# Sampling an image's edge columns with fewer taps and its last slice in both halves of the array; mixing with columns prepared two ahead

### Which function is being tuned?

```python
# layer 0: x + deform_conv(group_norm(x)); 3x3 taps, dilation 2, 2 groups
om = grouped_conv(x, offset_w, offset_b, DG)
off = om[:, :DG*2*KK].reshape(B, DG, KK, 2, Ho, Wo)
mask = sigmoid(om[:, DG*2*KK:]).reshape(B, DG, KK, Ho, Wo) * 2.0
py = off[:, :, :, 0] + (ky*DIL + grid_y)
px = off[:, :, :, 1] + (kx*DIL + grid_x)
val = bilinear_gather(xg, py, px) * mask[:, :, None]
out = einsum('bgckhw,ogck->bohw', val, w)
# layer 1: x + spectral_conv(group_norm(x)), weights complex, 128 x 128 x 32 x 32, twice
xf = rfft2(x, norm='forward')
top = einsum('bixy,ioxy->boxy', xf[:, :, :hm0, :hm1], w1)
bot = einsum('bixy,ioxy->boxy', xf[:, :, -hm0:, :hm1], w2)
out = irfft2(out_fft, s=(h, w), norm='forward')
```

### What does the change do?

The first patch of a row (j = 0) is sampled for the tap columns kx = 0 and 1 only, the last (j = 16) for kx = 1 and 2: 96 columns instead of 144. In the last slice, the second half of the array now holds the same rows of the image and samples patches 9 to 16 beside patches 0 to 8 in the first half: nine turns instead of 17, three groups instead of six, with ScalarE copying out three and VectorE the other three. For this VectorE also writes the last slice's weights into the second half, and two more DMAs load its patch. In layer 1 column 1 is turned and transformed between the first two mixes of column 0, and from then on the columns and spectra are prepared two ahead, with the transform behind `mix(y, 3)` instead of ahead of it. The hunks left out only follow with the counts that semaphores are waited for.

```diff
--- before.py
+++ after.py
@@ -156,7 +156,11 @@
 
         def patches_loaded(b, t):
 
-            return 288 * b + min(64 * (t // 2 + 1), 288) if t % 2 == 0 else 256 * b + 64 * (t // 2 + 1)
+            return (320 if t % 2 == 0 else 256) * b + 64 * (t // 2 + 1)
+
+        def sampled(b, t):
+
+            return PRIME + 51 * b + min(6 * t + 6, 51)
 
         def all_images(eng, step):
             with eng.Fori(0, B - 2) as b:
@@ -203,11 +207,12 @@
                 for c in range(max(t - 1, 0), min(t, NCH - 1) + 1):
                     sp.wait_ge(s_xs[c % 4], PRIME + 16 * (2 * b + c // 4 + 1))
                 sp.sem_inc(s_pass_sp, 1)
-                for h in range(1 if t == TILES - 1 else 2):
+                for h in range(2):
+                    at = 8 * t if t == TILES - 1 else 8 * t + 4 * h
                     for d in range(2):
                         dst = patch[t % 2][64 * h + d:64 * h + 64:2, 1 - d:NPATCH - d, :]
                         sp.dma_start(dst.rearrange("p j c -> p (j c)"),
-                                     xnt[8 * t + 4 * h:8 * t + 4 * h + 8].rearrange("w r k c -> (w r) (k c)")).then_inc(s_patch[t % 2], 16)
+                                     xnt[at:at + 8].rearrange("w r k c -> (w r) (k c)")).then_inc(s_patch[t % 2], 16)
 
             def store_turned(n, c):
 
...
@@ -301,9 +306,9 @@
 
                 k0 = 3 if t == TILES - 1 else 0
                 act.wait_ge(s_conv, PRIME + NCH * b + max(t - 1, 0))
-                for g in range(GROUPS):
+                for g in range(3 if t == TILES - 1 else GROUPS):
                     n = min(12, PC - 12 * g)
-                    act.wait_ge(s_smp, PRIME + 54 * b + 6 * t + g + 1)
+                    act.wait_ge(s_smp, PRIME + 51 * b + 6 * t + g + 1)
                     act.activation(val[t % 2][:, k0:, 0:4, 12 * g:12 * g + n],
                                    v_ps[0][g % 2][:, 0:432].rearrange("p (k r c) -> p k r c", r=4, c=12)[:, k0:, :, 0:n], ACT.Identity).then_inc(s_v0, 1)
 
...
@@ -444,9 +449,17 @@
 
             def lower_values(b, t):
                 dve.wait_ge(s_conv, PRIME + NCH * b + max(t - 1, 0))
+                if t == TILES - 1:
+                    for g in range(3):
+                        at = 12 * g + 36
+                        n = min(12, PC - at)
+                        dve.wait_ge(s_smp, PRIME + 51 * b + 6 * t + g + 1)
+                        dve.tensor_copy(val[t % 2][:, 3:, 0:4, at:at + n],
+                                        v_ps[1][g % 2][:, 0:432].rearrange("p (k r c) -> p k r c", r=4, c=12)[:, 3:, :, 0:n]).then_inc(s_v1, 1)
+                    return
                 for g in range(GROUPS):
                     n = min(12, PC - 12 * g)
-                    dve.wait_ge(s_smp, PRIME + 54 * b + 6 * t + g + 1)
+                    dve.wait_ge(s_smp, PRIME + 51 * b + 6 * t + g + 1)
                     dve.tensor_copy(val[t % 2][:, :, 4:8, 12 * g:12 * g + n],
                                     v_ps[1][g % 2][:, 0:432].rearrange("p (k r c) -> p k r c", r=4, c=12)[:, :, :, 0:n]).then_inc(s_v1, 1)
 
@@ -498,12 +511,12 @@
                         product(i, ky, 0, 0, ky, 2)
                     ins = product(i, ky, 2 - ky, 1, 0, 2)
                 if i > 0 and ky > 0:
-                    ins = product(i - 1, ky, 4 - ky, 0, 0, ky)
+                    for h in range(2 if i == NCH else 1):
+                        ins = product(i - 1, ky, 4 - ky, h, 0, ky)
                 ins.then_inc(s_out[ky], 1)
 
             def step(b, t, prep, ahead):
-                if t < NCH:
-                    lower_values(b, t)
+                lower_values(b, t)
                 if ahead and t == NCH:
                     moments(b + 2)
                 if ahead and 4 <= t < NCH:
@@ -586,22 +599,26 @@
                 pe.wait_ge(s_patch[t % 2], PRIME + patches_loaded(b, t))
                 last = t == TILES - 1
                 k0 = 12 if last else 0
-                for j in range(NPATCH):
-                    g, slot = j // 3, j % 3
+                for i in range(9 if last else NPATCH):
+                    g, slot = i // 3, i % 3
                     if slot == 0:
                         if g == 1 and mapped:
                             pe.wait_ge(s_cp, PRIME + 4 * (2 * b + 2 + t))
                             pe.wait_ge(s_sig, PRIME + 4 * (2 * b + 2 + t))
-                        pe.wait_ge(s_v0, PRIME + 54 * b + 6 * t + g - 1)
-                        if not last:
-                            pe.wait_ge(s_v1, PRIME + 48 * b + 6 * t + g - 1)
+                        pe.wait_ge(s_v0, PRIME + 51 * b + max(6 * t + g - 1, 0))
+                        pe.wait_ge(s_v1, PRIME + 51 * b + max(6 * t + g - 1, 0))
                         pe.sem_inc(s_pass_pe, 1)
-                    for h in range(1 if last else 2):
+                    for h in range(2):
+                        j = i + 9 * h if last else i
+                        if j == NPATCH:
+                            continue
                         for d in range(DG):
-                            out = v_ps[h][g % 2][CG * d:CG * (d + 1), 0:432].rearrange("p (r c) -> p r c", c=12)
-                            ins = pe.matmul(out[:, k0:, 4 * slot:4 * slot + 4], patch[t % 2][64 * h:64 * h + 64, j, CG * d:CG * (d + 1)],
-                                            samp[64 * h:64 * h + 64, d, k0:, 4 * j:4 * j + 4], start=True, stop=True)
-                    if slot == 2 or j == NPATCH - 1:
+                            out = v_ps[h][g % 2][CG * d:CG * (d + 1), 0:432].rearrange("p (y r c) -> p y r c", y=3, c=12)
+                            src = samp[64 * h:64 * h + 64, d].rearrange("p (y r) c -> p y r c", y=3)
+                            x0, x1 = 4 * (j == NPATCH - 1), 12 - 4 * (j == 0)
+                            ins = pe.matmul(out[:, k0 // 12:, x0:x1, 4 * slot:4 * slot + 4], patch[t % 2][64 * h:64 * h + 64, j, CG * d:CG * (d + 1)],
+                                            src[:, k0 // 12:, x0:x1, 4 * j:4 * j + 4], start=True, stop=True)
+                    if slot == 2 or i == NPATCH - 1:
                         ins.then_inc(s_smp, 1)
 
             def maps_tap(n, q, k):
...
@@ -1244,15 +1261,20 @@
             operand(0, 0)
             for y in range(KY):
                 operand(y, 1)
+                if y == 0:
+                    columns_copied(1)
+                elif y + 1 < KY:
+                    spectra_copied(y + 1)
                 mixed(y, 0)
+                if y == 0:
+                    spectra_copied(1)
                 operand(y, 2)
                 mixed(y, 1)
-                if y + 1 < KY:
-                    columns_copied(y + 1)
+                if y + 2 < KY:
+                    columns_copied(y + 2)
                 operand(y, 3)
                 mixed(y, 2)
                 if y + 1 < KY:
-                    spectra_copied(y + 1)
                     operand(y + 1, 0)
                 mixed(y, 3)
 
@@ -1289,10 +1311,10 @@
             def turn_columns(y):
 
                 for f in range(2):
-                    if y >= 2:
-                        pe.wait_ge(s_ce, NK * (y - 1) - 1 + f)
-                    elif y == 1:
-                        pe.wait_ge(s_fe, f + 1)
+                    if y >= 3:
+                        pe.wait_ge(s_ce, NK * (y - 2) - 1 + f)
+                    elif y >= 1:
+                        pe.wait_ge(s_fe, 2 * (y - 1) + f + 1)
                     for b in range(4 * f, 4 * f + 4):
                         ins = pe.transpose(y_ps[f][:, 128 * (b % 4):128 * (b % 4) + 128], slots[:, b, :, y], ident[:])
                     ins.then_inc(s_ft, 1)
...
@@ -1361,17 +1383,20 @@
                 mix(y, 0)
                 if y > 0:
                     turn_channels(y - 1)
+                else:
+                    turn_columns(1)
+                    transform_columns(1)
                 mix(y, 1)
                 if y > 0:
                     turn_modes(y - 1)
-                if y + 1 < KY:
-                    turn_columns(y + 1)
+                if y + 2 < KY:
+                    turn_columns(y + 2)
                 mix(y, 2)
                 if y > 0:
                     invert_rows(y - 1)
-                if y + 1 < KY:
-                    transform_columns(y + 1)
                 mix(y, 3)
+                if y + 2 < KY:
+                    transform_columns(y + 2)
             turn_channels(KY - 1)
             turn_modes(KY - 1)
             invert_rows(KY - 1)
```

More of the change, by code:

```diff
@@ L226, in step @@
             def step(b, t, prep, ahead):
-                sp.wait_ge(s_smp, PRIME + 54 * b + 6 * t + 6)
+                sp.wait_ge(s_smp, sampled(b, t))
                 sp.sem_inc(s_pass_sp, 1)
@@ L367, in step @@
                 upper_values(b, t)
-                act.wait_ge(s_smp, PRIME + 54 * b + 6 * t + 6)
+                act.wait_ge(s_smp, sampled(b, t))
                 if prep and t == 0:
@@ L665, in conv @@
                     pe.wait_ge(s_band, PRIME + NCH * b + m)
```

(16 more changed lines are left out.)

### What does the profiler show before the change?

How to read it: one execution, slowest core, us unless ns; L and a number is a source line. 1 busy time by engine, 2 the same in 40 slices (tenths; PEclk the granted TensorE clock), 3 DMA queues, 4 the chain that set the end, 5 groups by cost and what they waited for, 6 DMA issues and landing times. The chain is left out here.

```text
span 2262.4 us, 67603 instructions
## 1 busy us (share of the span) xinstructions
PE 2044.3 (90%) x28293; PEld 1609.1 (71%) x28293; DVE 1330.7 (59%) x2000; ACT 919.3 (41%) x1765; POOL 119.8 (5%) x98
## 2 busy tenths in 40 slices
PE   5799999999999999999999997987888777888888
PEld 2577677677677677677776775986676666677688
DVE  4686686686686686686685771663344334433434
ACT  2454544544544554554554543532222222222243
POOL 3100100100100100100010000000000000000000
PEclk9899999999999999999999999999999999998999
DMA  5253343343244244244243331749999999999988
GB/s 177 62 141 90 86 136 96 79 136 102 74 136 107 69 136 112 64 136 113 62 112 105 74 87 60 277 168 402 408 418 417 415 415 414 414 414 406 409 336 330
DMA packets 112645, 463.57 MB, mean 205 GB/s; under 512 B 12784, under 2 KB 46832, under 8 KB 63728
## 3 DMA queue, kind: packets, MB, share of 16 engines
q1 hardware_dynamic: 110064, 442.55, 56.2%
q0 software_dynamic: 2304, 16.78, 1.8%
HBM read 408.68 MB, written 50.59 MB: 203 GB/s over the span
## 5 line engine op out<-in xcount | busy, mean ns | idle before, releaser
L337 ACT ACTIVATE samp<-turn_ps 128x512 f32<-128x512 f32 x624 | 347.4, 597 | 243.7 <-PE turn_ps L656 243.6
L483 DVE TENSOR_TENSOR outer<-rowh,near 128x768 f32<-128x768 f32 (+1 forms) x448 | 348.7, 838 | 143.3 <-PE turn_ps L656 143.3
L1284 PE MATMUL l_ps<-pool,xin 128*16 128x128 f32 x8192 | 277.1, 281 | 128.1 <-DMA pool<-wspec 109.4
L656 PEld LDWEIGHTS turn_ps<-table_ident,outer 128*128 128x128 f32 x2496 | 288.7, 142 | 135.8 <-issue 103.5
L602 PE MATMUL v_ps<-samp,patch 64*64 64x144 f32 x9248 | 345.1, 286 | 27.3 <-DVE val L450 11.6
L307 ACT ACTIVATE val<-v_ps 128x432 f32<-128x432 f32 (+2 forms) x432 | 212.7, 499 | 374.2 <-PE v_ps L602 369.9
L602 PEld LDWEIGHTS v_ps<-samp,patch 64*64 64x64 f32 x9248 | 288.7, 133 | 87.3 <-issue 83.5
L656 PE MATMUL turn_ps<-table_ident,outer 128*128 128x128 f32 x2496 | 340.6, 275 | 4.9 <-ACT samp L337 4.6
L1284 PEld LDWEIGHTS l_ps<-pool,xin 128*16 128x16 f32 x8192 | 212.5, 99 | 177.0 <-DMA pool<-wspec 113.3
L450 DVE COPY val<-v_ps 128x432 f32<-128x432 f32 (+1 forms) x384 | 218.8, 581 | 97.6 <-PE v_ps L602 81.7
L672 PE MATMUL conv_ps<-val,wcv 128*128 128x384 f32 (+1 forms) x768 | 270.4, 433 | 0.0
(11 more groups left out here) (102 smaller groups left out, 2038.4 us busy)
## 6 DMA issues: line engine op xcount, KB each, us to landing
pool<-wspec SPq DMA_DIRECT2D x256, 1024.0 KB, 8.7
patch<-xn_scratch SPq DMA_DIRECT2D x272, 256.0 KB, 4.6
band<-x SPq DMA_DIRECT2D x64, 256.0 KB, 2.7
xn_scratch<-stage SPq DMA_DIRECT2D x64, 256.0 KB, 4.9
x_scratch<-band SPq DMA_DIRECT2D x64, 256.0 KB, 4.9
xin<-x_scratch SPq DMA_DIRECT2D x15, 1024.0 KB, 7.1
xraw<-x SPq DMA_DIRECT2D x7, 2048.0 KB, 8.3
pool<-x_scratch SPq DMA_DIRECT2D x12, 1024.0 KB, 9.0
```

Of the source, the lines that this page charges most:

```text
L337: act.activation(samp[:, :, 4 * k:4 * k + 4, 2 * (k % 3):2 * (k % 3) + W], turn_ps[bank(i, k)][:].rearrange("p (g r c) -> p g r c", g=DG, ...
L483: return dve.tensor_tensor(dst, rows[:, :, :, None].to_broadcast([128, n, WIN, WIN]), cols[:, :, None, :].to_broadcast([128, n, WIN, WIN]) ...
L656: ins = pe.transpose(turn_ps[bank(i, k)][:, 256 * g + 128 * j:256 * g + 128 * j + 128], src, ident[:])
L1284: ins = pe.matmul(m_ps[n % 2][32 * j:32 * j + 2 * B, q * C:(q + 1) * C], xs[n % 2][:, k, (1 - r) * B:(3 - r) * B], wt[:, k % (NB // 2), r, :],
```

### How long did it take before?

| | before |
|---|---|
| median of 3 runs | 2270.97 us (2261.84 to 2276.69) |
| profiled execution's own time | 2264.16 us |
| span of its trace | 2262.4 us |
| mean granted TensorE clock | 0.981 |
| TensorE matmul busy | 2044.3 us (90%) |
| VectorE busy | 1330.7 us (59%) |
| ScalarE busy | 919.3 us (41%) |

### What happened to the run time?

New time over old: 0.9834, so faster.

The kernel went from 2271.5 us (median of 6 runs, 2261.8 to 2276.7) to 2231.9 us (median of 6, 2229.9 to 2236.0): ratio 0.9834, 95% interval 0.9809 to 0.9860. That is 39.6 us less, where 23.7 us were forecast; the range of the prediction ended 5 us above the measured time.

What follows compares the result with a forecast made beforehand. The prediction took TensorE to bound layer 0 and the weight stream to bound mixing. It summed 10.5 + 13.8 - 1.6 = 22.7 us in layer 0 and 1 us in mixing: 2271 - 23.7, about 2247 us, range 2237 to 2259.

Steps and rivals of the forecast that it cites:

- 22.7 of them in layer 0: Layer 0, bounded by TensorE: 10.5 + 13.8 - 1.6 = 22.7 us earlier end.
- Edge patches, forecast 10.5 us: Layer 0 sampling: two patches in each of 8 slices of 8 images, 128 patches, save 10.5 us.
- The price of 0.082 us: Layer 0 sampling: saving per edge patch at 96 columns instead of 144, from 0.297 and 0.215 us a patch.
- The last slice in both halves of the array, forecast 13.8 us less 1.6 us for waiting: Layer 0: nine turns, 1.94 us instead of 3.66, 13.8 us over eight images; 0.2 us waiting allowed per image.
- The wait for the first copy: Layer 0, last slice: with three groups and two buffers TensorE waits a little, 0.2 us per image, 1.6 us.
- The step that failed in layer 0: Layer 0: what is added is three VectorE copies per image, some weights, and 1.6 us of TensorE waiting.
- The forecast's 0.297 us for a patch: Layer 0 sampling: a full slice's 5.05 us for 17 patches with 144 columns, taken as 0.297 us each.
- The forecast that the weight stream hides what mixing's new order takes away: Layer 1 mixing: weights set the pace and hide TensorE's waits; 1 us gained, 0 to 5 possible.
- the twelve of the forecast: Mixing: twelve profile slices read at 402 to 418 GB/s, as a sign that the weights set the pace.
- The forecast's way to the other side: Late VectorE copies (2 us per image), issue-limited edge patches, stream idle 10 us or more: about 2281 us; slower 0.04.

### Why the direction was right and the range too high

The forecast was 23.7 us, 22.7 of them in layer 0; the measured difference is 39.6 us, ratio 0.9834. Layer 0, where TensorE is busy almost without a break, gave 30.8 us of the 34.3 us between the two profiled executions, and most of that is what was forecast. One term had been left out of the sum, and one was too small.

1. Edge patches, forecast 10.5 us: right. A patch of 96 columns starts the next after 165 ns, one of 144 after 245 ns. With the edge patches alone sampling's busy time fell by 10.6 us and the kernel took 2258.4 us against 2268.8 (ratio 0.9961, 0.9946 to 0.9977). The price of 0.082 us was partly luck: it is the difference of two averages, 0.297 and 0.215 us, which both hold stalls and ends that the forecast did not set apart. These are nearly the same in both slices, 0.9 us of 5.05 and of 3.66, and so dropped out.
2. The last slice in both halves of the array, forecast 13.8 us less 1.6 us for waiting: right in sum. It fell from 3.66 to 2.07 us, 12.7 us over eight images. The wait for the first copy is there: the step into the last third of its patches takes 0.53 us instead of 0.165.
3. The step that failed in layer 0 is the one that listed what the change adds and takes away: it counted columns, copies and weights, and passed over the semaphore counts. It allowed 1.6 us more waiting; the idle time in front of the sampling matmuls fell by 7.4 us instead (27.3 to 19.9). Before, ScalarE made 54 copies an image and VectorE 48, so inside the loop over images TensorE's queue prepared two thresholds at the borders of the groups (270 register operations at L595, 276 at L597), the second one between the two waits. Since the last slice is shared, both engines count 51, one threshold does, and both waits stand in one instruction. The number that shows it: with equal counts alone, and nothing else of the change, this idle time fell by 6.4 us (27.3 to 20.9) at the same busy time, a full slice of the loop fell from 4.98 to 4.86 us, layer 0 ended 6.4 us earlier, and the kernel took 2258.7 us against 2268.8 (ratio 0.9957, 0.9944 to 0.9970). The last two images, whose thresholds are constants, did not change. The forecast's 0.297 us for a patch hid this: it is 0.245 us of matmuls plus a share of two stalls a slice and of its start and end.
4. The forecast that the weight stream hides what mixing's new order takes away, 1 us gained with 0 to 5 possible, was too small: with the new mixing alone the kernel took 2262.4 us against 2268.8 (ratio 0.9974, 0.9963 to 0.9984), 6.4 us less, with 3.6 to 8.4 in the interval. One trace was taken for the stage. Its 651.0 us from first to last mix was the shortest of four with the old order (to 655.3), against 648.0 and 649.0 with the new one. A stream of 402 to 418 GB/s (in eleven slices of the profile, not the twelve of the forecast) looked full; with the change the same slices read 411 to 418. With the old order the four mixes of a column were unevenly spaced (3.1 to 6.6 us from one to the next before, 4.8 to 5.3 with the new mixing alone), and the stream fell to 367 to 390 GB/s at the start of a column, where it holds 416 with the new one. Which part of the new order did this stays open.
5. The forecast's way to the other side did not come. VectorE was not 2 us late for the last slice, which took 2.07 us in all. Edge patches were not held back by the issuing of matmuls for four quarters of the array: they gave their 80 ns each. And the stream started mixing without a loss that lasts: the second mix began 7.6 instead of 3.4 us after the first, the eighth 36.2 instead of 36.1.

The parts add up: 10.4 us for the edge patches, 23.6 us for the last slice with its equal counts, and 6.4 us for mixing, by medians measured alone, make 40.4 us; together they gave 39.6. Each of these has an interval of 2 to 4 us to either side, so that the sum comes so close is partly luck. By the two profiled executions the surplus of layer 0 over its forecast is 8.1 us (30.8 against 22.7), of which the equal counts give 6.4.

The main cause of the measured outcome is thus less TensorE work in a stage that it bounds: sampling's busy time fell by 23.7 us, and layer 0 ended 30.8 us earlier. The surplus over the forecast is, as far as it is placed, the shorter waits that came with equal counts, 6.4 us of layer 0, and the new order of mixing, 6.4 us by the medians where 1 was forecast.

The stalls at patches 6 and 12 end with the copies that free the buffer, in the kernel before 0.28 and 0.30 us on top of the patch's 0.245, with the change 0.22 and 0.24, while most other steps of the slice stay at 0.245.

### What carries over to other kernels?

In a loop over a run-time index, look at what the queue of the bounding engine does between two waits: here thresholds that grew by different amounts cost a register operation each, and padding the smaller count to equality was worth 6.4 us of layer 0, against 9.1 us for the columns taken out of the edge patches. Divide a stage's time into the steady step and its stalls before scaling it by the amount of work. A stream that reads nearly full on the profile's page can still lose a per cent in dips, as this one did; compare several executions of before, and slices against the best slice, before calling a stage settled.

### What did the runs show of the hardware?

**Register operation between two waits.** In the trace of before each of the 276 register operations at L597 is recorded at 32 ns. The wait behind it, at L598, started 92 or 93 ns after the operation's start in 221 of them, and 97 or 98 ns after it in 34. With one such operation less, and the two waits in one instruction, the step into patch 6 of a loop's full slice fell from 524 to 466 ns (equal counts alone) or 467 ns (the whole change), and the time from the end of VectorE's copy to the next matmul from 160 to 102 ns. The step into patch 3 was 245 ns in all three traces. There the operation did not delay the matmuls: in the slice that starts at 710.08 us in before it ran at 710.15 us, 0.71 us ahead of the first matmul of patch 3 (710.87 us).

**Time of four quarter-array matmuls.** A full slice makes 68 sampling matmuls (17 patches of four) and has 136 records (row of 710.08 us in before), two for each. The records start in fours: with 144 columns the four start within 49 ns of one another (median in before), and the next four start 122 or 123 ns after the four ahead of them; with 96 columns, in the first patches of the kernel with edge patches alone, they start 82 or 83 ns after them. The columns fell to 0.67, and so did the step (82.5 of 122.5 ns). In the last slice of before, where only two quarters have work, two records start within 35 ns (median), and the step at 96 columns is 82 or 83 ns as well.
